# Small matmuls of a coupling network moved from concurrent tiles of TensorE to one shared position, and the filler work between them spread out

## The chip, the cores and the metric

One core of a Trainium2 chip. The metric is the device time of one launch in microseconds (us). The kernel computes two layers of a small model in float32, in one program, with every instruction, buffer and semaphore written by hand.

## The reference

`x` is [4, 512, 128], float32. Layer 0 adds to `x` a test-time-training attention of the normalised `x` and a coupling network of the same normalised `x`; layer 1 adds a state-space block and a mixture of experts. The change touches the coupling network only, which is this (`gf` comes from a small global network of the same make):

```python
out = x
for _ in range(3):
    h = gelu(out @ w1 + b1)      # 128 -> 128
    h = gelu(h @ w2 + b2)        # 128 -> 64
    h = gelu(h @ w3 + b3)        # 64 -> 32
    tf = sigmoid(h @ w4 + b4)    # 32 -> 1
    combined = 0.7 * gf + 0.3 * tf
    coupling = 0.1 + adaptive_range * (combined - 0.5) * 2.0
    out = out + coupling * twist(out)
```

The attention of layer 0 begins with `h = silu(x @ down_w + down_b)` and the projections of `h` by `wq`, `wk`, `wv` and the learning-rate weights. These projections don't depend on the coupling network, and the kernel does them in the same stage.

## The kernel before

The stage is in `layer0_in`. Everything of the coupling network lies transposed, features on partitions and 2048 tokens in the free dimension, cut into B = 4 batches of 512 columns. `CYC` = 3 cycles are run. The engines work from written-out orders, one per engine, and meet through semaphores.

Of each cycle, per batch `b` or per `pair` of batches (0, 1) and (2, 3):

- `first(cyc, b)` on PE, then `hidden1` (gelu) on ACT, 128x512 each. It reads `xs[cyc]`, which DVE updates.
- `second(cyc, b)`, 64 output partitions: batch `b` writes partitions 64·(b mod 2) of the bank `narrow(pair)`, so the two batches of a pair stand in different column halves of PE's array; `hidden2` takes both at once.
- `third(cyc, pair)`: `cw3d` holds w3 twice as a block diagonal (128 x 64), so one matmul serves both batches of a pair. Pair 0 writes partitions 0 to 63 of its bank, pair 1 partitions 64 to 127 of its own. `hidden3` puts them into `h3`, one tile of 128 partitions for all four batches.
- `fourth(cyc, b)`: batch `b` has its 32 features at partitions 32·b of `h3`. `cw4d` is w4 copied into 128 columns, so that the result stands on all 128 partitions. The four matmuls take 32 partitions each, at four different row positions of PE's array, and write four banks, `wide(0)` to `wide(3)`.
- `couple(cyc, b)` on ACT: a tanh, then a scale and shift into `coup`. Then DVE: `move` (L422) and the update (L428, in the last cycle L431); in cycles 0 and 1 POOL computes the next twist (L683, L687) beside it. `first` of the next cycle waits for DVE's update (`upd`).

Between these, PE and ACT work off 28 units of projection, one per call of `fill()`: on PE `rows_of(i, h)` (L449, two program matmuls of 128x385 into bank 6 or 7), on ACT two activations into `stage` (L576, L577). When both halves h of a token tile `i` are in `stage`, SP stores them (L338) to `rows_scratch` in device memory. PE's unit waits for ACT's unit of the same h before it (two units back), since the bank is reused. Where the fills stand between the steps is the hand-written order that the change edits. Before, per cycle: two `third`, one fill (two in cycles 1 and 2), four `fourth`, four fills, and so on.

The stage ends in a barrier of all engines (the block's end); the stage that follows, `ttt`, is the recurrence of 32 steps over `rows_scratch`. In this document a *unit* is one `rows_of` on PE; a *pass* is one of the two runs through the array that each float32 matmul of the program appears as in the trace, so a unit has four passes.

Of the kernel before, what the change touches and what calls it, by code (L numbers as in the profile page):

```python
# [15 lines left out]
P = 128  # L16
B, L, D = 4, 512, 128
# [171 lines left out]
def layer0_in(nc, a, const, out, g):  # L189

    sb, sem, con, bank = g["sb"], g["sem"], g["con"], g["bank"]
    cst, xt, ffnT, rows_d = g["cst"], g["xt"], g["ffnT"], g["rows_d"]
    wo, wo_bias, up = g["wo"], g["wo_bias"], g["up"]
    with ExitStack() as c:
# [11 lines left out]
        wo_raw, up_raw = sb("wo_raw", [P, 2, HD], c=c), sb("up_raw", [P, 2, D], c=c)  # L206
        upb_raw, up_bias = sb("upb_raw", [P, 1], c=c), sb("up_bias", [P, 1], c=c)
        cw1, cw2 = sb("cw1", [P, 128], c=c), sb("cw2", [P, 64], c=c)
        cw3d, cw4 = sb("cw3d", [P, 64], c=c), sb("cw4", [P, 1], c=c)
        cw4d = sb("cw4d", [P, P], c=c)  # L210
        cb1, cb2d, cb3d = sb("cb1", [P, 1], c=c), sb("cb2d", [P, 1], c=c), sb("cb3d", [P, 1], c=c)
        cb4, gb3 = sb("cb4", [P, 1], c=c), sb("gb3", [P, 1], c=c)
        gw1, gw2, gw3 = sb("gw1", [P, 64], c=c), sb("gw2", [64, 32], c=c), sb("gw3", [32, 1], c=c)
        gw3r = sb("gw3r", [32, P], c=c)
# [7 lines left out]
        cst_in, down_in, proj_in, late_in = (sem(n, c) for n in ("cst_in", "down_in", "proj_in", "late_in"))  # L222
        stats_done, std_done, xn_done = sem("stats_done", c), sem("std_done", c), sem("xn_done", c)
        xnT_mm = sem("xnT_mm", c)
        v_chain, cleared = sem("v_chain", c), sem("in_cleared", c)
# [4 lines left out]
        def load(eng, group, dst, src):  # L230
            eng.dma_start(dst, src).then_inc(group, 16)
            loads[group] += 16

        col = lambda v, n: v.rearrange("(k p) -> p k", k=n)
        with ExitStack() as c1:
# [7 lines left out]
            N = 512  # L243
            CYC = 3
            h1, h2 = sb("h1", [P, B, N], c=c1), sb("h2", [P, 2, N], c=c1)
            h3, tanh = sb("h3", [P, N], c=c1), sb("tanh", [P, B, N], c=c1)
            coup, move, turn = sb("coup", [P, B, N], c=c1), sb("move", [P, 2, N], c=c1), sb("turn", [P, 2, N], c=c1)
            x1 = xn[:].rearrange("p n d -> p (n d)")
            tw0, tw1 = sb("tw0", [P, TOK], c=c1), g["m1"].d0[:].rearrange("p n b c -> p (n b c)")[:, 0:TOK]
# [6 lines left out]
            layer_mm = [sem(f"cn_mm{n}", c1) for n in range(4)]  # L256
            layer_act = [sem(f"cn_act{n}", c1) for n in range(4)]
# [6 lines left out]
            wide = lambda b: bank[b]  # L264
            narrow = lambda pair: bank[4 + pair]
            rows_bank = lambda i, h: bank[4 + 2 * h + i] if i < PLAIN else bank[6 + h]
            units = lambda: iter([(i, h) for i in range(PLAIN, NT) for h in range(H)])
            pairs = ((0, 1), (2, 3))
# [26 lines left out]
            with nc.Block() as block:  # L295
                @block.sync
                def _(sp):
# [18 lines left out]
                        load(sp, late_in, dst[:], a["L0_ffn_" + name])  # L316
                    for k in range(2):
                        load(sp, late_in, cw3d[64 * k:64 * k + 64, 32 * k:32 * k + 32], a["L0_ffn_cn_w3"])
                        load(sp, late_in, cb2d[64 * k:64 * k + 64, :], a["L0_ffn_cn_b2"].rearrange("(p o) -> p o", o=1))
                    for b in range(B):  # L320
                        load(sp, late_in, cw4[32 * b:32 * b + 32, :], a["L0_ffn_cn_w4"])
                        load(sp, late_in, cb3d[32 * b:32 * b + 32, :], a["L0_ffn_cn_b3"].rearrange("(p o) -> p o", o=1))
                    for dst, name in ((cb1, "cn_b1"), (gb1, "gc_b1"), (gb2, "gc_b2")):
                        load(sp, late_in, dst[:], a["L0_ffn_" + name].rearrange("(p o) -> p o", o=1))
                    for dst, name in ((cb4, "cn_b4"), (gb3, "gc_b3"), (arange, "adaptive_range")):
# [6 lines left out]
                    for i in range(NT):  # L332
                        b, t0 = i // TPB, (i % TPB) * (P // K)
# [12 lines left out]
                @block.vector  # L346
                def _(dve):
                    ch = Chain(dve, v_chain)
                    nc.vector.memset(cw3d[:], 0.0).then_inc(cleared, 2)
                    dve.wait_ge(cleared, 2)  # L350

                    for b in range(B):
# [16 lines left out]
                    for b in range(B):  # L369
                        s = slice(b * TPB, (b + 1) * TPB)  # L370
# [10 lines left out]
                    for n in range(8):  # L381
                        t, m = divmod(n, 2)
# [12 lines left out]
                    ch.link(nc.vector.tensor_reduce(mean[:], xnT[:, :].rearrange("p (b l) -> p b l", b=B), AX, ALU.add))  # L395
                    nc.vector.tensor_scalar(mean[:], mean[:], 1.0 / L, None, ALU.mult).then_inc(mean_done, 1)
                    dve.wait_ge(late_in, loads[late_in])
                    nc.vector.tensor_copy(cw4d[:], cw4[:, 0:1].broadcast_to([P, P])).then_inc(v_chain, 2)
                    nc.vector.tensor_copy(gw3r[:], gw3[:, 0:1].broadcast_to([32, P])).then_inc(v_chain, 1)
                    nc.vector.tensor_scalar(half_b4[:], cb4[:], 0.5, None, ALU.mult).then_inc(v_chain, 1)  # L400
                    nc.vector.tensor_scalar(half_gb3[:], gb3[:], 0.5, None, ALU.mult).then_inc(v_chain, 1)
# [35 lines left out]
                def _(pe):  # L437
# [15 lines left out]
                    def fill():  # L453
                        rows_of(*next(left))
# [8 lines left out]
                    def first(cyc, b):  # L463
                        j = cyc * B + b
                        if cyc:
                            pe.wait_ge(upd, j - B + 1)
                            pe.wait_ge(layer_act[3], j - B + 1)
                        nc.tensor.matmul(wide(b)[:, :], cw1[:], xs[cyc][:, cols(b)], start=True, stop=True).then_inc(layer_mm[0], 1)

                    def second(cyc, b):  # L470
                        j, pair = cyc * B + b, b // 2
                        pe.wait_ge(layer_act[0], j + 1)
                        if cyc and b % 2 == 0:
                            pe.wait_ge(layer_act[2], 2 * (cyc - 1) + pair + 1)
                        at = 64 * (b % 2)
                        nc.tensor.matmul(narrow(pair)[at:at + 64, :], cw2[:], h1[:, b, :], start=True, stop=True).then_inc(layer_mm[1], 1)

                    def third(cyc, pair):
                        pe.wait_ge(layer_act[1], 2 * cyc + pair + 1)
                        nc.tensor.matmul(narrow(pair)[64 * pair:64 * pair + 64, :], cw3d[:], h2[:, pair, :], start=True,  # L480
                                         stop=True).then_inc(layer_mm[2], 1)

                    def fourth(cyc, b):
                        own = slice(32 * b, 32 * b + 32)
                        pe.wait_ge(layer_act[2], 2 * cyc + b // 2 + 1)
                        nc.tensor.matmul(wide(b)[:, :], cw4d[own, :], h3[own, :], start=True, stop=True).then_inc(layer_mm[3], 1)

                    pe.wait_ge(cst_in, 16)
                    for b in range(B):
# [5 lines left out]
                    for n in range(8):  # L495
                        t, m = divmod(n, 2)
                        pe.wait_ge(v_chain, turned_at[t])
                        if n >= 4:
                            pe.wait_ge(hT_done, n - 3)
                        nc.tensor.matmul(bank[n % 4][:, :], down[:, m * P:(m + 1) * P], xnT[:, t * 512:(t + 1) * 512],  # L500
                                         start=True, stop=True).then_inc(down_mm, 1)
# [11 lines left out]
                    for k in range(2):  # L513
                        mm = nc.tensor.matmul(bank[4][0:1, 0:HD], post_b[:, k:k + 1], wo_raw[:, k, :],
                                              start=(k == 0), stop=(k == 1))
                    mm.then_inc(bias_mm, 1)
                    for k in range(2):
                        mm = nc.tensor.matmul(bank[4][0:D, HD:HD + 1], up_raw[:, k, :], ln_b[:, k:k + 1],
                                              start=(k == 0), stop=(k == 1))
# [23 lines left out]
                    for cyc in range(CYC):  # L543
                        for pair in range(2):
                            third(cyc, pair)
                        fill()
                        if cyc:
                            fill()
                        for b in range(B):
                            fourth(cyc, b)  # L550
                        fill()
                        fill()
                        fill()
                        fill()
                        if cyc + 1 < CYC:
                            for b0, b1 in pairs:
                                first(cyc + 1, b0)
                                first(cyc + 1, b1)
                                fill()
                                second(cyc + 1, b0)  # L560
                                second(cyc + 1, b1)
                                fill()
                            fill()
                            if cyc:
                                fill()

                @block.scalar
                def _(act):
# [11 lines left out]
                    def fill():  # L580
                        rows_of(*next(left))

                    def gelu(dst, src, bias, mm, count, done):
                        act.wait_ge(mm, count)
                        act.activation(dst, src, ACT.Gelu, bias=bias).then_inc(done, 1)

                    def hidden1(cyc, b):
                        gelu(h1[:, b, :], wide(b)[:, :], cb1[:], layer_mm[0], cyc * B + b + 1, layer_act[0])

                    def hidden2(cyc, pair):  # L590
                        gelu(h2[:, pair, :], narrow(pair)[:, :], cb2d[:], layer_mm[1], cyc * B + 2 * pair + 2, layer_act[1])

                    def hidden3(cyc, pair):
                        own = slice(64 * pair, 64 * pair + 64)
                        gelu(h3[own, :], narrow(pair)[own, :], cb3d[own, :], layer_mm[2], 2 * cyc + pair + 1, layer_act[2])

                    def couple(cyc, b):

# [16 lines left out]
                    for b in range(B):  # L615
                        act.wait_ge(stats_done, b + 1)
                        s = slice(b * TPB, (b + 1) * TPB)
# [27 lines left out]
                    for cyc in range(CYC):  # L645
                        for pair in range(2):
                            hidden3(cyc, pair)
                        fill()
                        if cyc:
                            fill()  # L650
                        for b in range(B):
                            couple(cyc, b)
                            fill()
                        if cyc + 1 < CYC:
                            for pair, (b0, b1) in enumerate(pairs):
                                hidden1(cyc + 1, b0)
                                hidden1(cyc + 1, b1)
                                fill()
                                hidden2(cyc + 1, pair)
                                fill()  # L660
                            fill()
                            if cyc:
                                fill()

                @block.gpsimd
# [1245 lines left out]
```

## Time and profile before

| | |
|---|---|
| median of 3 runs | 487.49 us (484.1, 487.49, 488.5) |
| profiled execution: own time | 487.49 us |
| its span | 485.7 us |
| PE, DVE, ACT, POOL busy | 80%, 63%, 60%, 40% |
| coupling stage, first `third` to the end of PE's last unit | 45.65 to 107.45 us |
| recurrence begins on PE | 111.84 us |

The profiled execution's time is 1.8 us more than its span, for what lies around it, and equals the median. Busy shares are averages over stages with different limits. In the trace, matmuls are pipelined: each lasts longer than the distance to the next one, so the distances between starts tell what PE spends.

### The profile page before, as it was taken

How to read it: one execution, taken by the hardware profiler on the slowest of the kernel's cores; microseconds unless marked ns; L12 is line 12 of the kernel's file. 1: busy time of each engine (PE TensorE's matmuls, PEld its weight loads, DVE VectorE, ACT ScalarE, POOL GpSimd, SP SyncE). 2: the span in 40 equal slices, each digit the busy share in tenths (PEclk: the TensorE clock that was granted, in tenths of full speed). 3: DMA queues.
4: the chain of work that ended last, by engine and by line, in shares of the span. 5: the costliest groups of instructions: out<-in, count | busy, mean ns of one | idle time of the engine just before them, and what ended most of it. 6: DMA issues, size and time to landing. Idle time of an engine off the chain costs nothing. (4 is left out here: it accounts for less than half of the span.)

```text
span 485.7 us, 10292 instructions
## 1 busy us (share of the span) xinstructions
PE 390.9 (80%) x3168; PEld 266.0 (55%) x3168; DVE 307.6 (63%) x1066; ACT 291.9 (60%) x707; POOL 196.3 (40%) x279
## 2 busy tenths in 40 slices
PE   0799999986999999999970999973898456785990
PEld 0443444335777777777750577762543142665890
DVE  4664726333777777777761357777489896365096
ACT  1266858583666677666651446663578925696634
POOL 1001736403588888888863600005415760000003
PEclk9999999998899999999995579995899876997996
DMA  8120223243122222222123510000000001000003
GB/s 232 22 49 28 67 68 98 69 120 119 42 57 62 65 60 64 65 65 65 49 84 90 118 21 1 2 0 1 0 1 1 1 0 23 1 1 1 0 1 86
DMA packets 35355, 23.06 MB, mean 47 GB/s; under 512 B 10478, under 2 KB 35068, under 8 KB 35324
## 3 DMA queue, kind: packets, MB, share of 16 engines
q1 hardware_dynamic: 34908, 22.55, 17.3%
q8 instruction: 15, 0.25, 0.2%
q10 hardware_dynamic: 416, 0.13, 0.1%
q14 instruction: 16, 0.13, 0.1%
HBM read 13.20 MB, written 9.47 MB: 47 GB/s over the span
## 5 line engine op out<-in xcount | busy, mean ns | idle before, releaser
L449 PE MATMUL bank<-w,hT 128*128 128x385 f32 x128 | 45.6, 496 | 0.6 <-ACT stage L577 0.6
L906 ACT ACTIVATE win<-bank 128x384 f32<-128x384 f32 (+1 forms) x124 | 43.1, 399 | 0.0
L835 PE MATMUL bank<-win,wst 128*32 128x128 f32 x1024 | 42.7, 282 | 0.0
L449 PEld LDWEIGHTS bank<-w,hT 128*128 128x128 f32 x128 | 23.2, 189 | 25.0 <-issue 12.7
L1167 ACT ACTIVATE std_<-mv_,cst 128x2 f32<-128x2 f32 (+1 forms) x46 | 13.5, 296 | 37.2 <-DVE mv_ L1147 20.3
L1380 POOL TENSOR_TENSOR win<-win,lng 128x512 f32<-128x512 f32 x2 | 2.5, 1265 | 77.1 <-ACT win L1661 77.1
L835 PEld LDWEIGHTS bank<-win,wst 128*32 128x32 f32 x1024 | 25.3, 110 | 8.0 <-issue 0.6
L1396 PE MATMUL bank<-xn1T,w1e 128*128 128x512 f32 x32 | 17.7, 676 | 12.4 <-ACT he L1557 12.1
L973 POOL TENSOR_SCALAR xh<-raw,bmv,brs 128x128 f32<-128x128 f32 x32 | 25.4, 793 | 3.0 <-DVE brs L1025 2.9
L830 PE MATMUL bank<-win,cst 128*128 128x128 f32 x128 | 25.6, 283 | 0.7 <-DVE grad L1072 0.7
L966 POOL TENSOR_TENSOR xkm<-win,wst 128x256 f32<-128x256 f32 x32 | 19.6, 613 | 15.0 <-PE bank L852 12.7
L911 ACT ACTIVATE zstd<-zmv,cst 128x1 f32<-128x1 f32 x32 | 9.4, 294 | 26.5 <-DVE zmv L1049 26.5
L1858 POOL MEMSET region<- 128x2048 f32 x1 | 1.8, 1806 | 58.2 <-POOLq L1110 58.2
L576 ACT ACTIVATE stage<-bank 128x384 f32<-128x384 f32 x32 | 15.5, 485 | 11.7 <-PE bank L449 11.2
L852 PE MATMUL bank<-grad,xkm 32*128 32x128 f32 x496 | 22.5, 296 | 0.0
L958 POOL TENSOR_TENSOR gd<-wst,win 128x128 f32<-128x128 f32 x32 | 13.8, 432 | 21.4 <-POOLq L295 21.4
L1867 POOL TENSOR_TENSOR region<-region 128x512 f32<-128x512 f32 x8 | 11.9, 1492 | 25.4 <-DVE region L1721 25.4
L1217 PE MATMUL bank<-region,tT 128*128 128x256 f32 x64 | 21.9, 472 | 0.0
L422 DVE TENSOR_TENSOR move<-tw,coup 128x512 f32<-128x512 f32 x8 | 8.7, 1090 | 20.2 <-ACT coup L609 20.2
L1203 PE MATMUL bank<-cst,yn 128*128 128x128 f32 x32 | 8.0, 340 | 16.2 <-ACT yn L1184 14.2
L830 PEld LDWEIGHTS bank<-win,cst 128*128 128x128 f32 x128 | 20.1, 198 | 1.0 <-DVE grad L1072 0.9
L852 PEld LDWEIGHTS bank<-grad,xkm 32*128 32x128 f32 x496 | 16.6, 185 | 3.7
(300 smaller groups left out, 1193.6 us busy)
## 6 DMA issues: line engine op xcount, KB each, us to landing
rows_scratch<-stage SPq DMA_DIRECT2D x32, 192.5 KB
win<-rows_scratch SPq DMA_DIRECT2D x32, 192.5 KB, 2.4
attn_scratch<-ob SPq DMA_DIRECT2D x32, 64.0 KB, 1.6
att<-attn_scratch SPq DMA_DIRECT2D x32, 64.0 KB
xt<-in_L_attn_x SPq DMA_DIRECT2D x4, 256.0 KB, 5.9
out<-win SPq DMA_DIRECT2D x4, 256.0 KB, 2.4
cst<-in_constants SPq DMA_DIRECT2D x1, 535.5 KB, 4.3
w<-in_L_attn_wk SPq DMA_DIRECT2D x2, 128.0 KB, 4.9
```

The source lines that it names most:

```text
L449: mm = nc.tensor.matmul(rows_bank(i, h)[:, 0:RC], hT[:, k, i * P:(i + 1) * P], w4[:, k, h, :], start=(k == 0), stop=(k == 1))
L576: act.activation(stage[:, i % 2, h, 0:3 * F], src[:, 0:3 * F], ACT.Copy).then_inc(stage_done[h], 1)
L830: nc.tensor.matmul(dst[:, 0:F], con("ident"), w_sb[:, state, 2, :], start=True, stop=False, skip_group_check=True)
L835: mm = nc.tensor.matmul(dst[32 * b:32 * b + 32, 0:F], v[:, at:at + 2 * K], w_sb[:, state, first_slot(b) + h, :], start=False, stop=(h == 1 ...
L852: mm = nc.tensor.matmul(bank[b][:, h * F:(h + 1) * F], xkm[own, p % 2, h, :], grad[own, p % 2, :], start=False, stop=False, skip_group_che ...
L906: nc.scalar.activation(w_sb[:, state, at:at + n, :], bank[b][:, 0:n * F].rearrange("f (h g) -> f h g", h=n), ACT.Copy).then_inc(w_done, 1)
L958: nc.gpsimd.tensor_tensor(gd[:], grf[:], rows[:, p, F:2 * F], ALU.mult).then_inc(gd_done, 1)
L966: nc.gpsimd.tensor_tensor(xkm[:, p % 2, :, :], rows[:, p, 0:F][:, None, :].broadcast_to([P, H, F]), headt[:, :, None].broadcast_to([P, H, ...
L973: nc.gpsimd.tensor_scalar(xh[:], raw[:, p % 2, :], bmv[:, 0:1], brs[:, 0:1], ALU.subtract, ALU.mult).then_inc(xg_done, 1)
L1167: nc.scalar.activation(std[:, p, ks], mv[:, p, ks, 1], ACT.Sqrt, bias=con("eps5")).then_inc(std_done, 1)
L1217: ins = nc.tensor.matmul(dst, tT[:, 1 - p, 0, k * P:(k + 1) * P], wo[:, k, :], start=False, stop=(k == 1))
L1396: nc.tensor.matmul(bank[4 + n % 2][:, :], m1.w1[:, q, :], xn1T[:, tok], start=True, stop=True).then_inc(up_mm, 1)
```

## The change

Three edits belong together. `h3` becomes [64, 2, 512]: each pair lies at partitions 0 to 63, with its own columns. `third` writes partitions 0 to 63 of its bank for both pairs. `fourth` contracts over the 64 partitions of a pair with one of two weight tiles `cw4d[:, b % 2, :]`, in which the other batch's 32 rows are zero (a memset at the start). The biases and weights need two copies instead of four (8 small loads by SP where there were 12). And the fills are spread: one after each `third` and each `fourth`, and in cycle 0 one after each `first` and `second` of pair 0.

```diff
-        cw4d = sb("cw4d", [P, P], c=c)
+        cw4d = sb("cw4d", [64, 2, P], c=c)
...
-            h3, tanh = sb("h3", [P, N], c=c1), sb("tanh", [P, B, N], c=c1)
+            h3, tanh = sb("h3", [64, 2, N], c=c1), sb("tanh", [P, B, N], c=c1)
...
-                        load(sp, late_in, cb2d[64 * k:64 * k + 64, :], a["L0_ffn_cn_b2"].rearrange("(p o) -> p o", o=1))
-                    for b in range(B):
-                        load(sp, late_in, cw4[32 * b:32 * b + 32, :], a["L0_ffn_cn_w4"])
-                        load(sp, late_in, cb3d[32 * b:32 * b + 32, :], a["L0_ffn_cn_b3"].rearrange("(p o) -> p o", o=1))
+                        load(sp, late_in, cw4[32 * k:32 * k + 32, :], a["L0_ffn_cn_w4"])
+                        for dst, name, m in ((cb2d, "cn_b2", 64), (cb3d, "cn_b3", 32)):
+                            load(sp, late_in, dst[m * k:m * k + m, :], a["L0_ffn_" + name].rearrange("(p o) -> p o", o=1))
...
-                    nc.vector.memset(cw3d[:], 0.0).then_inc(cleared, 2)
+                    nc.vector.memset(cw4d[:], 0.0).then_inc(cleared, 1)
+                    nc.vector.memset(cw3d[:], 0.0).then_inc(cleared, 1)
...
-                    nc.vector.tensor_copy(cw4d[:], cw4[:, 0:1].broadcast_to([P, P])).then_inc(v_chain, 2)
+                    for k in range(2):
+                        s = slice(32 * k, 32 * k + 32)
+                        nc.vector.tensor_copy(cw4d[s, k, :], cw4[s, 0:1].broadcast_to([32, P])).then_inc(v_chain, 1)
...
                     def third(cyc, pair):
                         pe.wait_ge(layer_act[1], 2 * cyc + pair + 1)
-                        nc.tensor.matmul(narrow(pair)[64 * pair:64 * pair + 64, :], cw3d[:], h2[:, pair, :], start=True,
-                                         stop=True).then_inc(layer_mm[2], 1)
+                        nc.tensor.matmul(narrow(pair)[0:64, :], cw3d[:], h2[:, pair, :], start=True, stop=True).then_inc(layer_mm[2], 1)
 
                     def fourth(cyc, b):
-                        own = slice(32 * b, 32 * b + 32)
-                        pe.wait_ge(layer_act[2], 2 * cyc + b // 2 + 1)
-                        nc.tensor.matmul(wide(b)[:, :], cw4d[own, :], h3[own, :], start=True, stop=True).then_inc(layer_mm[3], 1)
+                        pair = b // 2
+                        pe.wait_ge(layer_act[2], 2 * cyc + pair + 1)
+                        nc.tensor.matmul(wide(b)[:, :], cw4d[:, b % 2, :], h3[:, pair, :], start=True, stop=True).then_inc(layer_mm[3], 1)
...
                         for pair in range(2):
                             third(cyc, pair)
-                        fill()
-                        if cyc:
                             fill()
                         for b in range(B):
                             fourth(cyc, b)
-                        fill()
-                        fill()
-                        fill()
-                        fill()
+                            fill()
```

PE's order at the beginning of cycle 0, before (banks 0 to 3 are `wide`, 4 and 5 `narrow`, 6 and 7 take the units; 64x512 and so on are the shape of the output):

```order
L480 MATMUL bank4<-h2,cw3d 64x512
L480 MATMUL bank5<-h2,cw3d 64x512
L449 MATMUL bank6<-w4,hT 128x385 x2
L486 MATMUL bank0<-h3,cw4d 128x512
L486 MATMUL bank1<-h3,cw4d 128x512
L486 MATMUL bank2<-h3,cw4d 128x512
L486 MATMUL bank3<-h3,cw4d 128x512
L449 MATMUL bank7<-w4,hT 128x385 x2
L449 MATMUL bank6<-w4,hT 128x385 x2
```

And the same place after the change:

```order
L482 MATMUL bank4<-h2,cw3d 64x512
L451 MATMUL bank6<-w4,hT 128x385 x2
L482 MATMUL bank5<-h2,cw3d 64x512
L451 MATMUL bank7<-w4,hT 128x385 x2
L487 MATMUL bank0<-h3,cw4d 128x512
L451 MATMUL bank6<-w4,hT 128x385 x2
L487 MATMUL bank1<-h3,cw4d 128x512
L451 MATMUL bank7<-w4,hT 128x385 x2
L487 MATMUL bank2<-h3,cw4d 128x512
L451 MATMUL bank6<-w4,hT 128x385 x2
L487 MATMUL bank3<-h3,cw4d 128x512
L451 MATMUL bank7<-w4,hT 128x385 x2
```

Each `third` and each `fourth` now stands alone between two units; six units are done by the end of this piece, where there were five. Cycles 1 and 2 begin the same way (six units there in both kernels).

PE's order later in cycle 0, before:

```order
L468 MATMUL bank0<-xn,cw1 128x512
L468 MATMUL bank1<-xn,cw1 128x512
L449 MATMUL bank7<-w4,hT 128x385 x2
L476 MATMUL bank4<-h1,cw2 64x512 x2
L449 MATMUL bank6<-w4,hT 128x385 x2
L468 MATMUL bank2<-xn,cw1 128x512
L468 MATMUL bank3<-xn,cw1 128x512
```

And after:

```order
L470 MATMUL bank0<-xn,cw1 128x512
L451 MATMUL bank6<-w4,hT 128x385 x2
L470 MATMUL bank1<-xn,cw1 128x512
L451 MATMUL bank7<-w4,hT 128x385 x2
L478 MATMUL bank4<-h1,cw2 64x512
L451 MATMUL bank6<-w4,hT 128x385 x2
L478 MATMUL bank4<-h1,cw2 64x512
L451 MATMUL bank7<-w4,hT 128x385 x2
L470 MATMUL bank2<-xn,cw1 128x512
L470 MATMUL bank3<-xn,cw1 128x512
```

In cycle 0 the two `first` and the two `second` of pair 0 are taken apart by units too; pair 1, and both pairs of cycle 1, keep the old pattern of two, unit, two, unit. Cycle 0 has 12 units in place of 10, cycle 1 has 10 in place of 12, cycle 2 has 6 in both. On ACT the activations are moved to match.

## Rows read from the trace of the kernel before

**Rows 1.** The page: span of the profiled execution.

```profile
span 485.7 us, 10292 instructions
```

**Rows 2.** Busy time of each engine in the coupling stage; last columns clock, DMA.

```profile
45.65:107.45 61.80, 57.76 (x181) 25.34 (x180) 28.29 (x23) 44.76 (x95) 26.62 (x16) 1.00 0.26 78
```

**Rows 3.** PE in order of time: start, length, line, tiles, shapes, passes, idle before.

```profile
28.24 5.34 PE L449 MATMUL bank<-w,hT 128*128 128x385 f32 x16
33.41 3.59 PE L468 MATMUL bank<-xnT,cw 128*128 128x512 f32 x8
36.94 1.02 PE L514 MATMUL bank<-wo_raw,post_b 128*1 128x256 f32 x4
...
45.65 1.65 PE L480 MATMUL bank<-h,cw3d 128*64 128x512 f32 x4
47.22 1.56 PE L449 MATMUL bank<-w,hT 128*128 128x385 f32 x4
48.72 1.14 PE L486 MATMUL bank<-h,cw4d 32*128 32x512 f32 x8
49.78 4.15 PE L449 MATMUL bank<-w,hT 128*128 128x385 f32 x12
...
64.01 1.12 PE L468 MATMUL bank<-xn,cw 128*128 128x512 f32 x2 [0.98 <-DVE xn L428]
64.97 1.46 PE L449 MATMUL bank<-w,hT 128*128 128x385 f32 x4
66.36 1.08 PE L476 MATMUL bank<-h,cw 128*64 128x512 f32 x4
67.37 2.85 PE L449 MATMUL bank<-w,hT 128*128 128x385 f32 x8
...
105.92 1.53 PE L449 MATMUL bank<-w,hT 128*128 128x385 f32 x4 [0.19 <-ACT stage L577]
111.84 0.30 PE L811 MATMUL bank<-cst,win 128*128 128x128 f32 x1 [4.39 <-PEq L295]
```

**Rows 4.** ACT in order of time, same columns, coupling stage.

```profile
48.82 0.49 ACT L576 ACTIVATE stage<-bank 128x384 f32<-128x384 f32 x1 [0.67 <-PE bank L449]
...
49.87 0.69 ACT L603 ACTIVATE tanh<-bank,half_b 128x512 f32<-128x512 f32 x1 [0.27 <-PE bank L486]
...
53.87 0.69 ACT L603 ACTIVATE tanh<-bank,half_b 128x512 f32<-128x512 f32 x1
54.59 0.81 ACT L609 ACTIVATE coup<-tanh,alpha,beta 128x512 f32<-128x512 f32 x1
...
55.82 0.68 ACT L603 ACTIVATE tanh<-bank,half_b 128x512 f32<-128x512 f32 x1
...
109.43 0.25 ACT L577 ACTIVATE stage<-bank,lrb 128x1 f32<-128x1 f32 x1
```

**Rows 5.** DVE in order of time, first cycle: first and last update.

```profile
51.44 0.69 DVE L422 TENSOR_TENSOR move<-tw,coup 128x512 f32<-128x512 f32 x1 [4.65 <-ACT coup L609]
...
62.29 1.67 DVE L428 TENSOR_TENSOR xn<-xnT,move 128x512 f32<-128x512 f32 x1
```

**Rows 6.** SP's DMA issues: the last stores of the rows.

```profile
109.76 1.27 SPq L338 DMA_DIRECT2D rows_scratch<-stage  x2
```

**Rows 7.** DVE, two groups with long idle time ahead of them.

```profile
L355 DVE BATCH_NORM_STATS2 stats<-xt 128x6 f32<-128x128 f32 x16 | 3.5, 281 | 5.8 <-DMA xt<-in_L_attn_x 5.7
...
L404 DVE COPY region<-bank 1x256 f32<-1x256 f32 x1 | 0.4, 411 | 5.6 <-PE bank L518 5.6
```

**Rows 8.** Stretch 266 to 286 us, output stage of layer 0: busy time, clock.

```profile
266.00:286.00 20.00, 18.76 (x49) 12.22 (x50) 7.48 (x41) 8.63 (x27) 8.57 (x4) 0.50 0.44 90
```

**Rows 9.** PE in order of time, output stage of layer 0: one line at both clocks.

```profile
281.29 2.08 PE L1217 MATMUL bank<-region,tT 128*128 128x256 f32 x4
...
286.42 1.13 PE L1217 MATMUL bank<-region,tT 128*128 128x256 f32 x4
...
289.31 1.13 PE L1217 MATMUL bank<-region,tT 128*128 128x256 f32 x4
```

More of the change, by code:

```diff
@@ L208, in layer0_in @@
         cw1, cw2 = sb("cw1", [P, 128], c=c), sb("cw2", [P, 64], c=c)
-        cw3d, cw4 = sb("cw3d", [P, 64], c=c), sb("cw4", [P, 1], c=c)
-        cw4d = sb("cw4d", [P, P], c=c)
-        cb1, cb2d, cb3d = sb("cb1", [P, 1], c=c), sb("cb2d", [P, 1], c=c), sb("cb3d", [P, 1], c=c)
+        cw3d, cw4 = sb("cw3d", [P, 64], c=c), sb("cw4", [64, 1], c=c)
+        cw4d = sb("cw4d", [64, 2, P], c=c)
+        cb1, cb2d, cb3d = sb("cb1", [P, 1], c=c), sb("cb2d", [P, 1], c=c), sb("cb3d", [64, 1], c=c)
         cb4, gb3 = sb("cb4", [P, 1], c=c), sb("gb3", [P, 1], c=c)
@@ L550, in _ @@
                             fourth(cyc, b)
-                        fill()
-                        fill()
-                        fill()
-                        fill()
+                            fill()
                         if cyc + 1 < CYC:
-                            for b0, b1 in pairs:
+                            for pair, (b0, b1) in enumerate(pairs):
+                                more = cyc == 0 and pair == 0
                                 first(cyc + 1, b0)
+                                if more:
+                                    fill()
                                 first(cyc + 1, b1)
@@ L560, in _ @@
                                 second(cyc + 1, b0)
+                                if more:
+                                    fill()
                                 second(cyc + 1, b1)
-                                fill()
-                            fill()
-                            if cyc:
                                 fill()
@@ L593, in hidden3 @@
                     def hidden3(cyc, pair):
-                        own = slice(64 * pair, 64 * pair + 64)
-                        gelu(h3[own, :], narrow(pair)[own, :], cb3d[own, :], layer_mm[2], 2 * cyc + pair + 1, layer_act[2])
+                        gelu(h3[:, pair, :], narrow(pair)[0:64, :], cb3d[:], layer_mm[2], 2 * cyc + pair + 1, layer_act[2])
                     def couple(cyc, b):
@@ L647, in _ @@
                             hidden3(cyc, pair)
-                        fill()
-                        if cyc:
                             fill()
@@ L655, in _ @@
                             for pair, (b0, b1) in enumerate(pairs):
+                                more = cyc == 0 and pair == 0
                                 hidden1(cyc + 1, b0)
+                                if more:
+                                    fill()
                                 hidden1(cyc + 1, b1)
                                 fill()
+                                if more:
+                                    fill()
                                 hidden2(cyc + 1, pair)
-                                fill()
-                            fill()
-                            if cyc:
                                 fill()
```

## The prediction, made before the changed kernel was run

> **What bounds the kernel now.** I first cut the trace into stages and took the busy time of each engine, since the change touches one stage only. From the first `third` at 45.65 us to the end of PE's last unit at 107.45, PE is busy 57.8 of 61.8 us, ACT 44.8, DVE 28.3, POOL 26.6, at the full clock, 1.00 or 2.4 GHz [rows 2]. So PE is the engine to watch, and the order of its work in time is the second view. There I read the distances between starts, because records overlap. The third view is ACT and DVE in order of time, for the chain by which a cycle hands over to the next, and the fourth the end of the stage, for who closes it.
>
> Two kinds of distance matter in PE's rows [rows 3]. The first shows which small matmuls now run beside each other. Eight passes of 512 columns at one full-array position (L468) take 36.94 - 33.41 = 3.53 us, 0.44 a pass, 0.88 a matmul. The eight passes of the four `fourth` (L486) take 49.78 - 48.72 = 1.06 us, and the two 64-column matmuls of a pair of `second` (L476), four passes, 67.37 - 66.36 = 1.01. So the four `fourth` cost PE little more than one, and so do two `second`; the two `third` are split over the array's halves the same way. That b0 of `fourth` is not ready before the group is through is seen on ACT: its tanh starts at 49.87, 1.15 us after the group's start [rows 4].
>
> The second is the cost of a unit, which depends on its neighbours. Four units after each other, with full-array work behind them, take 33.41 - 28.24 = 5.17, or 1.29 each. A unit between a full matmul and a tiled one takes 66.36 - 64.97 = 1.39. One between two tiled ones takes 48.72 - 47.22 = 1.50. Each change between the full array and a part of it thus costs about 0.10 us.
>
> The Trainium skill has the same in TensorEngine Tiling (Array Packing), Key Properties: a change of tiling mode, not of tile, drains TensorE. By that rule, the trace agrees, at 0.10 us a change. TensorE: Matmul & The Clock Gate, Part 3, adds that small matmuls at different row positions run concurrently, which rows 3 show too, and which the change gives up; its measured factor for four tiles of 32 rows is 3.07, and by it the four `fourth` in series would cost about 3.3 us where they now cost 1.06, an estimate from that page.
>
> **The change, part by part.** Prices from rows 3: a tiled step alone between units is put at 1.01 us, the value of the pair of `second`, whose two members lie on top of each other, so that one alone needs the same passes. Its lower bound is 0.88, a full matmul without any change of shape; the upper is 1.06, the group of `fourth`. A full `first` costs 0.88. A unit costs 1.50, 1.39 or 1.29 with two, one or no tiled neighbours.
>
> PE's work before, from 45.65 on, by these prices: three `third` groups and four `second` groups, 7 x 1.01; three `fourth` groups, 3 x 1.06; eight `first`, 8 x 0.88; units: cycle 0 has one at 1.50, a run of four at 1.39 + 3 x 1.29, three at 1.39 and a run of two at 2.79, together 13.7; cycle 1 a run of two, a run of four, three single ones, a run of three (4.08), 16.3; cycle 2 a run of two and one of four, 8.05. Sum 7.1 + 3.2 + 7.0 + 38.1 = 55.4. The stage took PE 61.8, so 6.3 us are waits, of which 0.98 stands ahead of the `first` of batch 3 [rows 3].
>
> PE's work after. The tiled steps all stand alone, but for three `second` pairs: 6 `third`, 12 `fourth`, 2 single `second` and 3 pairs make 23 x 1.01 = 23.2. Eight `first`, 7.0. Units: cycle 0 has seven between tiled neighbours, four with one, one with none, 10.5 + 5.6 + 1.3 = 17.4; cycle 1 six and four, 9.0 + 5.6 = 14.6; cycle 2 five and one, 7.5 + 1.4 = 8.9. Sum 23.2 + 7.0 + 17.4 + 14.6 + 8.9 = 71.1 us, 15.7 more than before. Of that the four `fourth` in series make 3 x (4.04 - 1.06) = 8.9, the `third` 3.0, the `second` 1.0, and the changes of shape the rest, 2.7.
>
> Do the waits of before absorb it? Only the 6.3 us that there are. A cycle's chain is: the first `coup` lets DVE start, and DVE's fourth update ends at 62.29 + 1.67 = 63.96, 12.5 us after 51.44 [rows 5]. From the start of `fourth` b0 to that `coup`'s end are 1.15 + 0.72 + 0.81 = 2.7 us [rows 4], so the `first` of batch 3 is ready 15.2 us after `fourth` b0 begins. After the change PE reaches it later than that: in cycle 1 the four `fourth` with units take 4 x 1.01 + 3 x 1.50 + 1.39 = 9.9, then 1.76 + 1.39 + 1.01 + 1.39 + 0.88, in all 16.4 us. In cycle 0 it is later still, by two units. So DVE and POOL are fully hidden and PE never waits for them. ACT does a `couple` and a unit in 55.82 - 53.87 = 1.95 us [rows 4], PE the `fourth` and unit in 2.51, so ACT doesn't hold PE up either. PE runs through, and its last unit ends at 45.65 + 71.1 = 116.7.
>
> The end of the stage. Before, ACT came last: it was behind PE and finished the `stage` writes at 109.43 + 0.25, 2.2 us after PE's end. This lag shrinks. The last unit starts at 116.7 - 1.4 = 115.3, the last `fourth` at 114.3; the tanh follows 1.15 later, 115.5, `coup` at 116.2 and the stage copy at 116.9 (by the unit it could start 48.82 - 47.22 = 1.6 after it, 116.9 too), its last piece (L577) about 0.4 later, 117.3, against 109.43 [rows 4]. SP issues the two stores 0.33 after that, for 1.27 us, and the recurrence begins 0.81 after their end [rows 3, 6]. DVE's last update, 1.5 us behind `coup`'s end at 117.0, is 0.4 ahead of SP's end. So the recurrence begins at 119.7 instead of 111.84: **7.9 us later**.
>
> The rest costs nothing. Four loads fewer and a larger memset lie at the start, where DVE waits 5.7 us for the input [rows 7]. The copy into `cw4d` in two pieces, each at most the 0.4 us of the copy L404, is ahead of DVE's wait of 5.6 us for a bias matmul [rows 7]; if that cover were gone, the second piece would cost at most that 0.4. The stores of the rows are spread more evenly than before; none is added. Nothing behind the stage is touched. Since the profiled time equals the median, 487.49, and its span is 485.7 [rows 1], the forecast is 487.5 + 7.9 = 495.4 us.
>
> **The rivals.** *The waits swallow it (same).* If a single tiled step cost 0.88 and changes of shape nothing in the new order, as when weights are loaded ahead of every step, PE's work would be 28 x 1.29 + 23 x 0.88 + 7.0 = 63.4, PE's end 109.1. ACT's last piece would then start at 109.7, 0.3 later than before: 487.8. For it: spreading the units does remove all 6.3 us of waits. Against it: the 1.50 and 1.39 are measured at such changes. Half way, with tiled steps at 0.88 and the unit prices kept, it is 7.9 - 23 x 0.13 = 4.9 later, 492.4.
>
> *The clock comes back earlier in the output stage of layer 0 (faster).* From 266 to 286 us PE works at half clock, 0.50 or 1.2 GHz [rows 8], after a long stretch without matmuls. One turn of that stage takes 286.42 - 281.29 = 5.1 us there and 289.31 - 286.42 = 2.9 at the full clock [rows 9]. The new kernel gets to this place at another time, and if the full clock came back t us earlier it would gain about 0.44 t. With the floor of the rival above (+0.3) that decides from t = 1 us on, and the gain can reach 8 us, 480; with my own sum (+7.9) it needs the whole stretch to be no slower. I put the case at 482. The low run of before, 484.1, shows that some such thing of 3 us exists. But nothing in the change aims at it.
>
> *The gap ahead of the recurrence shortens (less slow).* PE stood idle for 4.39 us there [rows 3]; after the change it is 119.7 - 116.7 = 3.0. If the clock stays up more in the first steps of the recurrence, up to about 1.5 us come back, 493.9. This is inside my range.
>
> **How the numbers follow.** PE-bound with everything in series, at +4.9 to +9: 0.70. The waits swallow it, 0 to +4.9: 0.23. Faster by the clock: 0.04. Slower than 498, by a lost clock or by single tiled steps over 1.06: 0.03. A measurement of this kernel tells about 1% from no change; 1% is 4.9 us, which is right at the lower edge of the main case, and the runs of before spread by 4 us. So slower by over 1% gets 0.71, within 1% 0.26, faster by over 1% 0.03. The range runs from 489.5, into the middle of the second case, to 498.5: the sum with 1.06 for each tiled step, 496.5, and 2 us of the spread of the runs.
>
> **What would show it.** In the new profile the four `fourth` of a cycle should stand 2.5 us apart (2.2 if the floor holds), a unit among them 1.5 and a tiled step 1.0 long. PE should have no idle time over 0.2 us between 45.65 and about 116.7. DVE's first wait for `coup` should grow, and the recurrence begin at 119.7. If PE's passes of `fourth` are found overlapping those of the units, or ACT is what PE waits for, the reasoning is wrong. If the stage takes 8 us more and the total doesn't, the clock later on has paid.

## The result, and where the time went

| | before | changed |
|---|---|---|
| median | 487.77 us (4 runs) | 494.63 us (4 runs) |
| profiled execution, span | 485.7 us | 493.2 us |
| recurrence begins on PE | 111.84 us | 120.14 us |

The ratio is 1.0152, 95% interval 1.0112 to 1.0193: slower by 1.5%. The medians are 6.9 us apart (1.4%), where 7.9 were forecast; the recorded ratios, here and in the table of the experiments, are not those of the two medians. PE of the changed kernel from its first `third` to the end of its last unit, in the columns of [rows 2]:

```profile
45.94:117.32 71.38, 71.38 (x181) 28.05 (x180) 29.06 (x24) 47.83 (x98) 26.50 (x16) 1.00 0.26 75
```

The first two numbers are equal: 71.38 us long, 71.38 us busy, no idle time at all, the same 181 passes as before. In [rows 2] they were 61.80 and 57.76. The forecast sum was 71.1. PE in order of time, changed kernel:

```profile
45.94 1.07 PE L482 MATMUL bank<-h,cw3d 128*64 128x512 f32 x2
46.94 1.56 PE L451 MATMUL bank<-w,hT 128*128 128x385 f32 x4
48.43 1.07 PE L482 MATMUL bank<-h,cw3d 128*64 128x512 f32 x2
49.44 1.56 PE L451 MATMUL bank<-w,hT 128*128 128x385 f32 x4
50.93 1.12 PE L487 MATMUL bank<-h,cw4d 64*128 64x512 f32 x2
51.98 1.56 PE L451 MATMUL bank<-w,hT 128*128 128x385 f32 x4
53.47 1.12 PE L487 MATMUL bank<-h,cw4d 64*128 64x512 f32 x2
...
59.61 1.56 PE L451 MATMUL bank<-w,hT 128*128 128x385 f32 x4
61.01 1.02 PE L470 MATMUL bank<-xn,cw 128*128 128x512 f32 x2
61.87 1.46 PE L451 MATMUL bank<-w,hT 128*128 128x385 f32 x4
63.16 1.02 PE L470 MATMUL bank<-xn,cw 128*128 128x512 f32 x2
...
115.76 1.56 PE L451 MATMUL bank<-w,hT 128*128 128x385 f32 x4
120.14 0.45 PE L808 MATMUL bank<-cst,win 128*128 128x128 f32 x1 [2.82 <-PEq L295]
```

Read the distances. A `fourth` alone takes 51.98 - 50.93 = 1.05, a `third` alone 1.00, a unit between two tiled steps 1.49, one with one tiled neighbour 61.01 - 59.61 = 1.40, one between two full matmuls 63.16 - 61.87 = 1.29, a full `first` 0.86. The four `fourth` of [rows 3] took 1.06 together.

The end of the stage on ACT, then on DVE, then SP's last stores, one fence for each:

```profile
115.87 0.69 ACT L600 ACTIVATE tanh<-bank,half_b 128x512 f32<-128x512 f32 x1 [0.41 <-PE bank L487]
116.59 0.81 ACT L606 ACTIVATE coup<-tanh,alpha,beta 128x512 f32<-128x512 f32 x1
117.36 0.49 ACT L574 ACTIVATE stage<-bank 128x384 f32<-128x384 f32 x1
117.75 0.26 ACT L575 ACTIVATE stage<-bank,lrb 128x1 f32<-128x1 f32 x1
```

```profile
53.65 0.69 DVE L424 TENSOR_TENSOR move<-tw,coup 128x512 f32<-128x512 f32 x1 [6.57 <-ACT coup L606]
...
118.16 0.75 DVE L433 SCALAR_TENSOR_TENSOR ffnT<-xnT,up_bias,move 128x512 f32<-128x512 f32 x1
```

```profile
118.08 1.27 SPq L337 DMA_DIRECT2D rows_scratch<-stage  x2
```

ACT's last piece starts at 117.75, 8.3 us behind [rows 4]; SP closes the stage as before [rows 6]; DVE is 0.4 us ahead of it. DVE's wait for the first `coup` grew from 4.65 [rows 5] to 6.57. So the recurrence begins 8.3 us later. Counted from the first `third`, which itself begins 0.29 us later here, it is 74.20 against 66.19 us, 8.0 more. The whole span is 7.5 us longer; 0.8 us come back later.

### The profile page after: what moved, and what is told of

It is laid out like the page before. It is cut to its first block and busy times, and to the rows that moved or that the text cites. A ratio compares the mean times of both kernels' runs of the same rounds, so it can differ in the third digit from the quotient of the medians.

```text
span 493.2 us, 10289 instructions
## 1 busy us (share of the span) xinstructions
PE 404.1 (82%) x3168; PEld 268.1 (54%) x3168; DVE 307.6 (62%) x1068; ACT 293.9 (60%) x707; POOL 196.5 (40%) x279
## 5 line engine op out<-in xcount | busy, mean ns | idle before, releaser
L451 PE MATMUL bank<-w,hT 128*128 128x385 f32 x128 | 48.5, 505 | 0.0
L574 ACT ACTIVATE stage<-bank 128x384 f32<-128x384 f32 x32 | 15.7, 492 | 15.2 <-PE bank L451 15.2
```

The costliest lines, as they stand in the source:

```text
L451: mm = nc.tensor.matmul(rows_bank(i, h)[:, 0:RC], hT[:, k, i * P:(i + 1) * P], w4[:, k, h, :], start=(k == 0), stop=(k == 1))
L574: act.activation(stage[:, i % 2, h, 0:3 * F], src[:, 0:3 * F], ACT.Copy).then_inc(stage_done[h], 1)
```

## The experiments

All ratios are to runs of the kernel before that were taken beside them (median 487.75 us for the first four kernels, 487.02 for the last two). Each kernel was profiled too; "recurrence" is when its first matmul starts, 111.84 in the kernel before and 120.14 in the changed one. The last column counts it from the start of the first `third`, which lies between 45.35 and 45.94 us in the eight profiles; the kernel before has 66.19 there and the changed one 74.20. In every experiment the activations on ACT are moved to match the units.

| kernel | median us | ratio (95%) | recurrence | from first `third` |
|---|---|---|---|---|
| e1_layout_only | 495.22 | 1.0157 (1.0115 to 1.0199) | 118.99 | 73.20 |
| e2_order_only | 495.27 | 1.0133 (1.0081 to 1.0185) | 119.55 | 74.20 |
| e3_spread_firsts | 483.05 | 0.9897 (0.9857 to 0.9937) | 107.92 | 62.13 |
| e4_full_fourth | 491.57 | 1.0077 (1.0047 to 1.0107) | 115.83 | 70.02 |
| e5_fourth_pairs | 484.15 | 0.9950 (0.9931 to 0.9969) | 108.92 | 63.25 |
| e6_layout_on_e3 | 491.60 | 1.0100 (1.0070 to 1.0131) | 117.08 | 71.49 |

**Layout alone.** The changed kernel with the units put back where they were:

```diff
                         for pair in range(2):
                             third(cyc, pair)
-                            fill()
+                        fill()
+                        if cyc:
+                            fill()
                         for b in range(B):
                             fourth(cyc, b)
-                            fill()
+                        fill()
+                        fill()
+                        fill()
+                        fill()
...
```

(The units among the `first` and `second` are put back too.)

> The new layout of h3 and cw4d (64 partitions, one position of the array), with the units in the old order, so that two third and four fourth stand in a row but run one after the other. My theory, PE's time by prices of shape: third pair 1.89 instead of 1.01, fourth group 3.65 instead of 1.06, 10.4 us more work, of which the waits of before take most; in the last cycle ACT ends 11.7 us after the first fourth instead of 9.2. Recurrence begins 4.8 us later than before, total 492.5. Rival, that the new order alone costs the time: no change, 488. Rival, that the layout alone costs all of it: 495.

Measured 495.22, as slow as the whole change. PE, and in a second fence ACT's copy of the first unit behind the `fourth`:

```profile
45.79 1.93 PE L482 MATMUL bank<-h,cw3d 128*64 128x512 f32 x4
47.65 1.56 PE L451 MATMUL bank<-w,hT 128*128 128x385 f32 x4
49.14 3.70 PE L487 MATMUL bank<-h,cw4d 64*128 64x512 f32 x8
52.77 4.15 PE L451 MATMUL bank<-w,hT 128*128 128x385 f32 x12
57.11 1.53 PE L451 MATMUL bank<-w,hT 128*128 128x385 f32 x4 [0.19 <-ACT stage L578]
...
61.58 1.56 PE L478 MATMUL bank<-h,cw 128*64 128x512 f32 x4
63.08 1.56 PE L451 MATMUL bank<-w,hT 128*128 128x385 f32 x4
64.48 1.02 PE L470 MATMUL bank<-xn,cw 128*128 128x512 f32 x2
65.67 1.12 PE L470 MATMUL bank<-xn,cw 128*128 128x512 f32 x2 [0.17 <-DVE xn L430]
...
105.10 3.70 PE L487 MATMUL bank<-h,cw4d 64*128 64x512 f32 x8
```

```profile
54.37 0.49 ACT L577 ACTIVATE stage<-bank 128x384 f32<-128x384 f32 x1 [2.53 <-PE bank L451]
```

The group prices came out as expected, 1.86 for two `third` and 3.63 for four `fourth`. What missed is the recurrence, 7.2 us later, not 4.8. I had let PE run through; in each of the first two cycles it waits about 1.4 us: 0.45 among the four units (52.77 to the `first` at 58.48 is 5.71, against 5.26 by the prices), 0.49 in the `second` (63.08 - 61.58 = 1.50, against 1.01), 0.4 ahead of and in the `first` of batch 3. With four `fourth` in a row ACT gets its first unit late, after 2.53 us of idle time, and runs behind. The last `fourth` group starts at 105.10 and not at 102.5, where my prices put it; from there ACT ends 11.7 us later, at 116.82, as expected. So the layout alone costs 7.0 of the change's 8.0 us, counted from the first `third`.

**Order alone.** The kernel before, with the units placed as in the change and nothing else:

```diff
                         for pair in range(2):
                             third(cyc, pair)
-                        fill()
-                        if cyc:
                             fill()
                         for b in range(B):
                             fourth(cyc, b)
-                        fill()
-                        fill()
-                        fill()
-                        fill()
+                            fill()
...
```

(The units among the `first` and `second` of cycle 0 are placed as in the change too.)

> The old layout (fourth at four row positions, third at two column positions), with the units in the new order, so that no two tiled steps of a group stand next to each other. My theory: the gain of the positions needs neighbours, so each third and fourth alone costs PE about 1.0 us as in the change, and the whole is as slow as the change: recurrence begins 8 us later than before, 495. Rival, that the layout is what costs: 488 to 490.

Measured 495.27 (its runs go from 492.5 to 497.75). PE, first cycle and the start of the next:

```profile
50.34 1.12 PE L486 MATMUL bank<-h,cw4d 32*128 32x512 f32 x2
52.88 1.12 PE L486 MATMUL bank<-h,cw4d 32*128 32x512 f32 x2
55.42 1.12 PE L486 MATMUL bank<-h,cw4d 32*128 32x512 f32 x2
57.97 1.12 PE L486 MATMUL bank<-h,cw4d 32*128 32x512 f32 x2
75.31 1.07 PE L480 MATMUL bank<-h,cw3d 128*64 128x512 f32 x2
```

A `fourth` every 2.54 us, exactly as in the change (50.93 to 53.47), although each has a row position of its own. Different positions gain nothing when a unit on the full array stands between. From the first `third` to the recurrence this kernel takes 74.20 us, the same as the change: once the order is changed, the layout adds nothing. The other way round, the order adds 1.0 us to the layout's 7.0. The parts don't sum.

**What a change of shape costs.** The order of the change, with `fourth` on the full array:

```diff
-        cw4d = sb("cw4d", [P, P], c=c)
+        cw4d = sb("cw4d", [P, B, P], c=c)
...
-                        own = slice(32 * b, 32 * b + 32)
-                        pe.wait_ge(layer_act[2], 2 * cyc + b // 2 + 1)
-                        nc.tensor.matmul(wide(b)[:, :], cw4d[own, :], h3[own, :], start=True, stop=True).then_inc(layer_mm[3], 1)
+                        pe.wait_ge(layer_act[2], 2 * cyc + 2)
+                        nc.tensor.matmul(wide(b)[:, :], cw4d[:, b, :], h3[:, :], start=True, stop=True).then_inc(layer_mm[3], 1)
...
```

(`cw4d` is cleared and filled at the start with four copies; each `fourth` now waits for both pairs of `hidden3`, since it reads all 128 partitions.)

> The new order of the units, with h3 in the old layout of 128 partitions and four weight tiles padded with zeros to 128 rows, so that each fourth is a full-array matmul; third stays tiled. My theory, a change between full and tiled shape costs PE about 0.10 us on either side: each fourth with its unit is cheaper by 0.13 + 0.21, 4.1 us in all against the change, so 490.7. Rival, that the bubbles belong to the semaphore waits and not to the shape: no difference to the change, 495.

Measured 491.57, and the recurrence at 115.83, 4.3 us ahead of the changed kernel (4.2 from the first `third`), 4.1 expected. PE:

```profile
50.70 1.02 PE L490 MATMUL bank<-h,cw4d 128*128 128x512 f32 x2
52.86 1.02 PE L490 MATMUL bank<-h,cw4d 128*128 128x512 f32 x2
55.01 1.02 PE L490 MATMUL bank<-h,cw4d 128*128 128x512 f32 x2
```

One every 2.15 instead of 2.54 us, in the order of e2_order_only and with as many passes. The waits on semaphores are still there, so they don't make the bubbles. That it is the change of shape, and not the tiled matmul itself, is seen in e1_layout_only: there the second to fourth `fourth` of a group, each behind another of its own shape, take (3.63 - 1.05) / 3 = 0.86 us, as much as a full `first`. So leaving and entering the full array costs 0.39 us a turn, 0.19 in the `fourth` (1.05 against 0.86) and 0.20 in the unit (1.49 against 1.29). The Trainium skill (TensorEngine Tiling (Array Packing), Key Properties) states the drain at a change of mode; this run agrees.

The weight loads of the changed kernel, PEld, show what goes with the bubble:

```profile
51.98 0.94 PEld L451 LDWEIGHTS bank<-w,hT 128*128 128x128 f32 x4 [0.76 <-issue]
...
60.69 0.51 PEld L470 LDWEIGHTS bank<-xn,cw 128*128 128x128 f32 x2
```

Behind a tiled `fourth` the unit's first weight load starts with its first matmul, at 51.98; behind a full unit the load for `first` starts at 60.69, 0.32 us ahead of its matmul at 61.01.

**The order of before, made better.** In the kernel before, PE waited for DVE ahead of every second `first`, four times; [rows 3] has one of them, and this is another:

```profile
57.25 1.13 PE L468 MATMUL bank<-xn,cw 128*128 128x512 f32 x2 [0.74 <-DVE xn L428]
```

A unit between the two `first` needs no change of shape:

```diff
                             for b0, b1 in pairs:
                                 first(cyc + 1, b0)
+                                fill()
                                 first(cyc + 1, b1)
                                 fill()
                                 second(cyc + 1, b0)
                                 second(cyc + 1, b1)
                                 fill()
-                            fill()
-                            if cyc:
-                                fill()
```

(and the second unit behind `third` in cycle 2 only.)

> The old layout and the old groups of third, fourth and second, but in each of the first two cycles a unit stands between the two first of a pair, where PE waited for DVE (0.74 to 1.00 us, four times), and the units are 11, 11 and 6 per cycle. My theory: no change of shape is added, the four waits (3.5 us) go, the first third then begins earlier in cycles 1 and 2, and the end of the stage comes 3.5 to 4.5 us sooner: 483.5. Rival, that ACT takes over as the bound, since it ends the stage: 487 to 488.

Measured 483.05, 1.0% faster than the kernel before and 2.3% faster than the changed one. PE busy in its stage, and the place of the unit:

```profile
45.79:103.53 57.74, 57.17 (x181) 25.89 (x180) 28.22 (x23) 44.35 (x95) 26.52 (x16) 1.00 0.28 83
```

```profile
55.64 1.02 PE L468 MATMUL bank<-xn,cw 128*128 128x512 f32 x2
56.49 1.46 PE L449 MATMUL bank<-w,hT 128*128 128x385 f32 x4
57.79 1.02 PE L468 MATMUL bank<-xn,cw 128*128 128x512 f32 x2
```

The stage is 57.74 us instead of 61.80, and the waits for DVE are gone. ACT didn't take over: it still ends the stage, and PE still waits 0.45 us for it among the four units of each cycle (49.93 to 55.64 is 5.71, against 5.26 by the prices), as in the kernel before.

**Two neighbours.** As e3_spread_firsts, with this in place of four `fourth` and four units:

```diff
+                        for b0, b1 in pairs:
+                            fourth(cyc, b0)
+                            fourth(cyc, b1)
+                            fill()
+                            fill()
```

> The order of e3_spread_firsts and the old layout, but the fourth stand in twos with two units behind each two. My theory: two neighbours at different row positions already share the array, so a group of two takes PE about 1.03 us and the split costs one more group and two more changes of shape, 1.2 us a cycle, of which the short waits take a part: recurrence 1.5 to 2.4 us later than in e3_spread_firsts, 485. Rival, that the four tiles only pay together: a group of two takes 1.9 us, 488 or more.

Measured 484.15; the recurrence is 1.0 us later than in e3_spread_firsts, less than the 1.5 expected (1.1 from the first `third`). PE:

```profile
48.74 1.13 PE L486 MATMUL bank<-h,cw4d 32*128 32x512 f32 x4
49.79 2.85 PE L449 MATMUL bank<-w,hT 128*128 128x385 f32 x8
```

Two together take 1.05 us, as long as one alone or four. The expectation was too high because the split also ends the wait of 0.45 us for ACT among the four units, and ACT's lag at the end shrinks: PE's stage is 2.0 us longer (59.70 against 57.74), but PE's idle time ahead of the recurrence falls from 4.39 to 3.55 us.

**The new layout where no waits absorb it.** The units of e3_spread_firsts in the changed kernel (the diff of that experiment, on top of the change).

> The order of e3_spread_firsts with the layout of the change (64 partitions, one position). My theory: the groups take 1.85 (third) and 3.63 us (fourth) as in e1_layout_only, 3.4 us more a cycle than in e3_spread_firsts, with few waits left to take it; the first fourth of the last cycle comes 7 us later and ACT ends 2.5 us later behind it: recurrence 9 to 9.5 us later than in e3_spread_firsts, 492.5. Rival, that the slack of ACT or DVE hides a part: 488 to 490.

The recurrence came 117.08 - 107.92 = 9.2 us later than in e3_spread_firsts (9.4 from the first `third`), as expected, and the median is 491.60. Its profiled execution, 489.3, was the shortest of its five runs (489.3 to 492.4), and the next section shows why.

## What the clock does behind the stage

The output stage of layer 0, from its first transpose to the beginning of layer 1; last but two the granted clock. First the kernel before, then the changed one, then e6_layout_on_e3:

```profile
266.10:332.79 66.69, 58.47 (x273) 42.78 (x273) 40.71 (x201) 37.78 (x124) 8.51 (x5) 0.81 0.13 28
```

```profile
274.03:340.20 66.17, 58.02 (x272) 42.16 (x273) 40.60 (x201) 37.99 (x124) 8.52 (x5) 0.84 0.12 28
```

```profile
271.28:333.73 62.45, 52.99 (x273) 38.94 (x273) 40.59 (x201) 37.88 (x124) 8.53 (x5) 0.91 0.13 29
```

In e6_layout_on_e3 the full clock came back earlier. Its first matmul of the group of [rows 9] at the full clock's length is this one:

```profile
281.95 1.13 PE L1213 MATMUL bank<-region,tT 128*128 128x256 f32 x4
```

That is 10.7 us behind the first transpose at 271.28; in the kernel before it is 20.3 us behind (286.42 - 266.10), and in the other six profiles 20.0 to 20.3. The same work took 62.45 us instead of 66.69: 4.2 us, the mechanism and about half of the largest size that I gave my faster rival. One profile in eight doesn't tell whether the placement of the units had a part in it. It did not come in the changed kernel, where 0.5 us of the 0.8 given back lie here. Over the eight kernels the time from the start of the recurrence to the end of the span, where they have the same work, goes from 370.4 (e6_layout_on_e3) to 376.4 us (e2_order_only). So the span of one profile can't rank kernels that lie within some 6 us; the start of the recurrence, counted from the first `third`, can, which is why it stands in the table.

The clock also falls at the start of the recurrence. Its first 20 us, in the kernel before and then in the changed one:

```profile
111.84:131.84 20.00, 18.19 (x214) 14.97 (x214) 10.02 (x47) 9.56 (x30) 10.26 (x22) 0.83 0.17 51
```

```profile
120.14:140.14 20.00, 18.20 (x215) 14.93 (x216) 10.30 (x48) 9.81 (x32) 10.40 (x22) 0.84 0.14 43
```

## Why the prediction was right, by its steps

- *PE bounds the stage and nothing else takes over*: right. PE ran 71.38 us without idle time; forecast 71.1 and none over 0.2.
- *Prices of units and of tiled steps*: right within 0.05. One reading was short: the 0.10 us for each change of shape is only what the unit pays, and the tiled step pays about as much again, which the sum had inside its 1.01 for the step. The sum is whole by that, but of the 15.7 us more belongs to the changes of shape than the 2.7 that I gave them. Alone `fourth` costs 1.05 where I had 1.01, `third` 1.00, `first` 0.86 where I had 0.88. The floor of the first rival (0.88 alone, no price for a change of shape) is refuted by the changed kernel and by e4_full_fourth.
- *Waits of before absorb 6.3 us of 15.7*: right for the whole change, since its order leaves none (my own terms, 61.8 - 55.4, make it 6.4). But I split the 15.7 into 8.9 for the `fourth` in series, 3.0 for the `third` and so on, as if the parts could be undone apart. e1_layout_only and e2_order_only show that they can't: from the first `third`, the layout alone costs 7.0 us, the order alone 8.0, and both together 8.0. And my expectation for e1_layout_only took PE as running through there as well, which it doesn't: up to the last group of `fourth` it waits 2.8 us.
- *End of the stage*: the lag of ACT behind PE shrank as worked out. ACT's last piece came at 117.75, forecast 117.3; of the 0.4, 0.29 is a later start of the first `third`, which lies between 45.35 and 45.94 in the eight profiles and is not explained by the change.
- *Nothing behind the stage*: missed by 0.8 us. The gap ahead of the recurrence shrank from 4.39 to 2.82 us (forecast 3.0), but the clock fell at the start of the recurrence all the same. In its first 20 us the granted clock is 0.83 before and 0.84 after, and up to the output stage the changed kernel is 0.4 us shorter (153.89 against 154.26), so the rival that expected up to 1.5 us from it stays small.
- *Cover at the start*: right. The two copies into `cw4d` took 0.46 us where one took 0.23, in front of DVE's wait.

The total, 494.63 for 495.4, is in part luck: +0.4 in the stage stands against -0.8 behind it, and the rest is within the scatter of runs.

## What to carry to other kernels

In this kernel small matmuls at different positions of the array cost as little as one matmul only while they stood next to each other; put the filler between the groups, and next to matmuls of the filler's own shape. Where the filler goes, look for the waits in the order of time: here units moved into the waits for DVE between two full matmuls gained 1.0% (e3_spread_firsts), and units spread between tiled steps lost 1.3% (e2_order_only). Before undoing one half of a change, ask whether both halves break the same thing.

## What the runs showed of the hardware

- Two or four float32 matmuls of 32 rows and 512 columns, at different row positions and in a row, take PE 1.05 to 1.06 us, one alone 1.05: inside a group the second to the fourth add no more than 0.01. At one shared position four take 3.63 us.
- A unit of full-array passes costs 1.29 us between full neighbours and 1.49 between tiled ones; a full matmul in place of a tiled one saved 0.39 us a turn (2.54 to 2.15), though it uses four times the rows of the one in e2_order_only.
- In the output stage of layer 0, after 13 us without matmuls, PE ran at half clock (0.50, 1.2 GHz) and was first seen at the full one (1.00, 2.4 GHz) some 20 us behind the first matmul in seven of the eight profiles and 10.7 us behind it in one; that was worth 4.2 us.
